# Interleaving short and long score rows in the first attention of a post-norm layer, with a new map of PSUM banks

**Trace summary.** One profiled execution on the slowest core, in us unless ns is written; L12 is line 12 of the kernel. 1 busy time (PEld: TensorE's weight loads), 2 busy tenths in 40 slices (PEclk: granted clock), 3 DMA queues, 4 the chain that ended last, 5 costly groups with the idle time before them and its releaser, 6 DMA issues.

```text
span 2564.7 us, 35892 instructions; the slowest of 8 cores (2510.3 to 2564.7 us)
## 1 busy us (share of the span) xinstructions
PE 2371.1 (92%) x11072; PEld 1074.5 (42%) x11072; DVE 1524.5 (59%) x2640; ACT 745.8 (29%) x1449; POOL 411.8 (16%) x635
## 2 busy tenths in 40 slices
PE   4867799899889999899999999899999999999998
PEld 1334443344334444344444444434444444444443
DVE  2467555788778883547775222368877777613344
ACT  3467512565555661004442000011221221200000
POOL 5765500000000000101111100001111111110000
PEclk9888899999999999899999999999999999999999
DMA  9989894999998988968999588949986665687666
GB/s 158 156 184 154 138 247 123 134 169 151 151 149 154 165 153 150 193 147 130 187 173 206 94 169 157 129 58 147 159 166 97 88 90 85 84 161 160 140 153 200
DMA packets 464938, 378.92 MB, mean 148 GB/s; under 512 B 334064, under 2 KB 362736, under 8 KB 462448
## 3 DMA queue, kind: packets, MB, share of 16 engines
q0 software_dynamic: 77424, 168.39, 44.9%
q1 hardware_dynamic: 387328, 208.24, 37.1%
HBM read 399.68 MB, written 65.01 MB: 181 GB/s over the span
## 4 chain that ended last, share of the span: by engine, by line
PE 70%; DMA 13%; DVE 5%; issue 5%; SPq 3%; ACT 2%; POOL 2%; DVEq 0%; ACTq 0%; POOLq 0%
PE SC L1178 7%; PE SA L1178 7%; PE SD L1178 5%; PE SA L1233 5%; PE SB L1178 5%; PE SD L1233 5%; PE SC L1233 5%; PE SB L1233 5%; PE SD L1117 5%; DMA PTo<-PGo 3%; DMA PTo<-P 3%; PE SC L1117 3%; SPq L593 3%; PE SC L1035 2%; DMA dw<-wd 2%
## 5 line engine op out<-in xcount | busy, mean ns | idle before, releaser
L1557 DVE TENSOR_REDUCE nmx<-SA 128x1 f32<-128x1024 f32 (+1 forms) x176 | 181.9, 1037 | 39.1 <-PE SA L1007 31.2
L1351 ACT ACTIVATE P<-SA,nmx 128x1024 bf16<-128x1024 f32 x128 | 142.7, 1114 | 156.2 <-DVE nmx L1557 153.6
L1557 DVE TENSOR_REDUCE nmx<-SB 128x1 f32<-128x384 f32 (+7 forms) x176 | 132.5, 758 | 47.1 <-PE SB L1013 46.0
L1626 DVE TENSOR_SCALAR dw<-dw 128x2048 bf16<-128x2048 bf16 x40 | 27.7, 693 | 211.1 <-DMA dw<-wd 211.1
L1515 ACT COPY zt<-SA 128x512 f32<-128x512 f32 x8 | 4.7, 586 | 478.7 <-PE SA L1233 474.3
L1117 PE MATMUL SD<-yT,gw 128*128 128x512 f16 x512 | 136.7, 394 | 1.4 <-DMA yT<-y1b 1.4
L1117 PE MATMUL SD<-yT,uw 128*128 128x512 f16 x512 | 131.0, 381 | 0.0
L914 POOL DMA_DIRECT2D a_0a<-wg x128 | 68.0, 533 | 385.7 <-PE SA L1178 221.5
L1178 PE MATMUL SA<-ys_m,a_0a 128*128 128x512 f16 x512 | 121.5, 380 | 2.1 <-ACT zt L1400 2.1
L1178 PE MATMUL SA<-yT,a_0a 128*128 128x512 f16 x512 | 121.8, 381 | 0.3 <-DVE zt L1686 0.3
L1178 PE MATMUL SC<-yT,a_1a 128*128 128x512 f16 x512 | 120.9, 379 | 0.3 <-DVE zt L1686 0.3
(11 more groups left out here) (281 smaller groups left out, 4701.9 us busy)
## 6 DMA issues: line engine op xcount, KB each, us to landing
a_0a<-wg POOLq DMA_DIRECT2D x128, 256.0 KB, 5.2
a_1a<-wu POOLq DMA_DIRECT2D x128, 256.0 KB, 6.8
dwf<-wd POOLq DMA_DIRECT2D x43, 512.0 KB, 7.5
dw<-wd POOLq DMA_DIRECT2D x40, 512.0 KB, 9.5
z_d<-zy SPq DMA_DIRECT2D x72, 256.0 KB, 5.8
rl<-z_d SPq DMA_DIRECT2D x72, 256.0 KB, 8.3
zy<-y_d SPq DMA_DIRECT2D x64, 256.0 KB, 8.7
gw<-wg POOLq DMA_DIRECT2D x24, 512.0 KB, 6.9
```

What stands on the lines that cost most here:

```text
L1351: s.activation(probs(h, i)[:, k0:k1], score_bank(st)[:, 0:k1 - k0], AF.Exp, bias=nmx[:, g % 4, c, i % 4:i % 4 + 1], accum_out=lsum[:, g % ...
L1557: v.tensor_reduce(nmx[:, g % 4, c, i % 4:i % 4 + 1], score_bank(st)[:, 0:k1 - k0], AX.X, ALU.max, negate=True).then_inc(vM, 1)
L1626: v.tensor_scalar(buf[:, :], buf[:, :], -128.0, None, ALU.add).then_inc(vWd, 1)
```

**Old kernel.**

| | us |
|---|---|
| median of the timed runs | 2589.7 (2578.95 to 2639.01) |
| the profiled execution's own time | 2566.26 |
| its span on the slowest core | 2564.7 |
| TensorE busy over the span | 2371.1 (92%) |
| VectorE busy | 1524.5 (59%) |
| ScalarE busy | 745.8 (29%) |
| GpSimd busy | 411.8 (16%) |
| 220 to 250 us (inside the first attention): TensorE, VectorE, ScalarE, GpSimd busy of 30.0 | 19.88, 23.79, 22.95, 21.99 |

**Reference program.**

```python
# 16 heads, 2048 tokens, width 2048, head size 128, causal
c_kv, x_dq = x @ W_dkv, x @ W_dq                    # (2048, 128) each
k_rope = rope(x @ W_kr)
q_nope, q_rope = x_dq @ W_qc[h], rope(x_dq @ W_qr[h])
k_nope, v = c_kv @ W_uk[h], c_kv @ W_uv[h]
score = q_nope @ k_nope.T + q_rope @ k_rope.T       # per head
out = softmax(causal(score) / sqrt(128)) @ v
x = layernorm(x + concat(out) @ W_o)
gate, up = silu(x @ Wg.T), x @ Wu.T                 # 5632 wide, weights stored as integers
x = layernorm(x + (gate * up) @ Wd.T)
```

**Modification.** The list of steps of a head changes from rows 0 to 7 to 0, 4, 1, 5, 2, 6, 3, 7. The short rows go to the single banks 0 and 1 in turn, the long rows to the bank pairs SB and SC in turn, so that every step waits for the exponential four steps earlier. The last row of a head's short group is now step 6 of 8 and not step 3 of 8; everything that is counted from a group's last row (reciprocals, products with the latents, head outputs) moves with it by the program's own formulas. The first output projection tile is placed at two steps after the last but one group's products end (its head output comes right before it), and no longer directly ahead of the last group's first product.

```diff
@@ -90,9 +90,7 @@
 
 
 
-
-BANK_SINCE = (3, 4, 4, 5, 5, 4, 3, 3)
-STEPS = [(h, i, 0) for h in range(NH) for i in range(8)]
+STEPS = [(h, i, 0) for h in range(NH) for i in (0, 4, 1, 5, 2, 6, 3, 7)]
 NS0 = len(STEPS)
 STEPS += [(h, i, c) for h in range(NH) for i in range(8, 16) for c in range(2)]
 NSTEP = len(STEPS)
@@ -416,8 +414,8 @@
                 return SP4[s % 2]
             i = STEPS[s][1]
             if i < 4:
-                return SP4[i // 2][:, (i % 2) * 512:(i % 2) * 512 + 512]
-            return SP4[(2, 0, 1, 2)[i - 4]]
+                return BK[i % 2]
+            return SP4[1 + i % 2]
 
         def value_bank(g):
             return BK[6 + g % 2] if g < NG0 else BK[4]
@@ -998,8 +996,8 @@
                     t.wait_ge(vX, 28)
                 elif late:
                     t.wait_ge(aE, s - 1)
-                elif h > 0 or i > 4:
-                    t.wait_ge(aE, s - BANK_SINCE[i] + 1)
+                elif s >= 4:
+                    t.wait_ge(aE, s - 3)
                 diag = k1 == (i + 1) * 128
                 for a in range(k0, k1, 512):
                     b = min(a + 512, k1)
@@ -1268,9 +1266,9 @@
                 for g in range(NG0):
                     if OUT0[g] + 2 == s:
                         head_values(g)
+                if OUT0[NG0 - 2] + 2 == s:
+                    out_projection(0)
                 for g, kb in AV0.get(s, ()):
-                    if (g, kb) == (NG0 - 1, 0):
-                        out_projection(0)
                     values(g, kb)
             for ti in range(1, 8):
                 out_projection(ti)
```

**Forecast.** It took the first attention to be bound by the long group's buffer loop, no engine being full: 2589.7 us plus 22 (17 for the loop, 5 at the stage's end), less a few for faster transposes, gave 2608 us, range 2587 to 2630.

**Effect.** Run time went up by 1.3%.

The changed kernel took 2612.6 us (median; 2583.37 to 2967.42) against 2586.6 us for the kernel before in the same runs (2551.93 to 2880.42). The ratio is 1.0134, 95% interval 1.0097 to 1.0172, which is 25 to 44 us. The long upper ends of both spreads are executions in which the cores of one die or of both had a lower clock; the ratios leave them out.

A forecast was written before the change was run, and what follows sets the result against it.

The forecast's parts named there:

- no engine is full; a loop through the buffers of the long group sets the pace: First attention: row 4 waits for the transpose of two heads before; 18.0 us per two heads, engines idle the last 3.0.
- the loop grows by 2.4 us a turn, 17 us in all: Long group's loop: three short rows add about 1.75 us, the short group's scaling about 0.7; seven turns in 16 heads.
- the deeper score buffers save nothing: First attention: no gain from deeper score buffers, since the waits for ScalarE come from the same buffer-loop stall.
- at the end of the stage TensorE waits for the last landing, 5 us more: First attention's end: TensorE takes the last group's first products before the projection, so waits for the last transpose: about 5 us.
- the lost cover: First attention's end: output projection tile 0 no longer runs while the last transpose lands; about 5 us more.
- a few us off: First attention: deduction of a few us if the transposes, issued farther from each other, get faster.
- its strongest way to a faster kernel: First attention: 9.0 us from issue to landing shrink by 3, short transpose no longer queuing between long ones; about 2585 us.

**Why the prediction was right, and where its terms were off.**

**The main cause.** The change made the kernel 1.34% slower, mainly because it lengthened the loop through the two buffers of the long group (rows 4 to 7). A long group's first exponential may start only when the transpose of two heads earlier has landed, and that transpose can start only when row 7 is done and scaled. The new order puts three short rows between row 4 and row 7. In the mean this part of a turn grew from 4.58 to 7.26 us and the whole turn from 19.1 to 22.2 us, and seven turns make 21.8 us (core 7). With a third long buffer in both kernels, fifteen heads took 125.65 us in the old order and 126.22 in the new, and not 142.38 and 166.55 (core 0): of the 24.2 us that the new order cost in these heads, 23.6 went away with the loop. The rest of the loss is at the end of the stage: from the last turn to the first output projection matmul it took 11.6 us more.

**The step "no engine is full; a loop through the buffers of the long group sets the pace": right.** The third buffer alone, in the kernel before, took 16.7 us out of the fifteen heads, and the kernel's ratio was 0.9928 (0.9864 to 0.9993). One reading in that step was wrong: the forecast had all engines standing still for the last 3.0 us of the turn that it read. ScalarE did, and TensorE for all but the first 0.7 us, but VectorE worked for the first 1.9 us of it (until 248.07) and GpSimd to its end, first on the long group, then on the short one (core 7, kernel before):

```profile
245.56 2.10 POOL L819 TENSOR_SCALAR PGo<-PGo,nrm 128x896 bf16<-128x896 bf16 x2
247.64 2.05 POOL L819 TENSOR_SCALAR PGe<-PGe,nrm 128x128 bf16<-128x128 bf16 x4
```

This changes nothing in the sum. The turn that the forecast read, 18.0 us, was also a short one; the mean was 19.1.

**The step "the loop grows by 2.4 us a turn, 17 us in all": right in mechanism, too small.** It grew by 3.1 us, 21.8 in all. The three short exponentials were sized right, at about 1.8 us. The short group's scaling ahead of the long group's was forecast at 0.7 us; it came to 0.5 in the mean, as VectorE reached the long group's reciprocal sooner. The term that was missing is ScalarE's wait for row 7's maximum, which grew by 0.84 us a turn in the mean and stood at about 1.4 us from head 6 on. Row 7's scores stand in TensorE's order behind a head output that waits for ScalarE's own cast (0.41 us in the turn read closely), then four products, and all this runs just after the standstill, at a granted clock of 0.50. The same work took 2.10 us there and 1.26 in the next head at 1.00, where ScalarE waited only 0.60 us. With the head outputs one step later the wait after a standstill fell to 0.58 us and in the other heads to nothing, but the turn stayed at 22.2 us on core 7: the products then waited for VectorE's copy of that output, and the reciprocal came late.

**The step "the deeper score buffers save nothing": not contradicted, and not tested alone.** The new order and the new banks were never run apart. With the loop widened in both kernels, fifteen heads were not faster with them (126.22 against 125.65 us).

**The step "at the end of the stage TensorE waits for the last landing, 5 us more": right in mechanism, the stretch was mis-sized.** From row 4 of head 14 to the first output projection matmul it took 31.9 us and not 20.3, so 11.6 more on core 7. Of this, 3.4 come before head 15 begins: head 14's longer way from row 4 to row 7, which the forecast did not count after its seventh turn. TensorE's wait for the landing is 3.8 us; eight products, a head output and its copy follow before the projection can start. With the last group's products put back behind the projection tile, this stretch shrank by 2.8 us on core 0 and 4.8 on core 7, so the 5 us was about right for the lost cover alone. The kernel's ratio was then 1.0096 (1.0037 to 1.0156), which is not resolved from 1.0134. The rest, some 4 us, goes with the order: row 3, the last of the short group, now comes at step 6 of head 15 and not at step 3, so the sums and head outputs before the projection are late too. That part is read from the trace and was not run by itself.

**The stage's start gave back 1.3 us**, which was not in the sum: row 4 of head 0 starts right after row 0 (1.18 us after it and not 2.46).

**The transposes did not get faster.** The forecast took a few us off for this, and its strongest way to a faster kernel had each land 3 us sooner. From the issue to the row 4 that it releases took 9.84 us before and 9.77 after in the mean of seven turns, so neither came. The 2585 us of that way also left out the 5 us at the stage's end that the forecast itself counted; with them it would have been 2590. The transposes that the loop waits for are issued beside a load of a W_o block, with the short group's transpose already out of the way.

**Part of the closeness is luck.** The median of 2612.6 us lies 5 us above the forecast of 2608, and inside its range. But the forecast loss was 18 us (17 and 5, less a few), and the trace has 21.8, 11.6 and -1.3; the ratio times 2586.6 us is 35 us, nearly twice the forecast. The two medians, over all executions, differ by only 26 us, and the kernel before came out 3 us faster than the 2589.7 us that the forecast began from.

**What to carry to other kernels.**

When a stage waits at regular places for a buffer, write down the loop: from the buffer's first write, over the last write, the pass over it and its transfer, to the next first write. An order that spreads a group's writes apart lengthens that loop by all that is put between them, even if no engine does more work, and more depth in PSUM is no way round it, as the loop runs through SBUF; here it showed no gain. The Trainium skill, "Perfetto Trace Analysis", Optimization Strategy, says that the same gap repeating on the engine that should be busy can mean too few buffers; the trace agrees for SBUF, with seven waits of 2.8 to 5.2 us in the kernel before (ScalarE on core 7, with TensorE idle behind it) and none for these buffers with a third one.

**What the runs showed of the hardware.**

The same transpose of 3328 elements per partition kept SyncE's queue busy for 6.5 to 9.0 us when a load of a W_o block (512 KB) was issued beside it, and for 3.8 to 4.9 us without one, on the eight cores of the kernels before and after. The loads go with the even heads, but head 14 has none, and its transpose took 3.8 to 4.2 us. From issue to landing two transposes after the change took 9.1 us with a load and 6.0 without (core 7). Timeline of SyncE's queue and GpSimd, core 1 of the changed kernel:

```profile
250.78 7.02 SPq L580 DMA_TRANSPOSE PTo<-PGo  x1
...
259.45 4.28 SPq L580 DMA_TRANSPOSE PTo<-PGo  x1
```

```profile
250.60 0.58 POOL L752 DMA_DIRECT2D wob<-wo  x1
```

All seven waits of ScalarE for a long transpose are in even heads, whose transposes had this load beside them. No run moved the loads, so what the loop would gain without them is open.

The clock that TensorE was granted followed the standstills. By windows of core 7 (busy time of TensorE, weight loads, VectorE, ScalarE, GpSimd; granted clock, DMA share, GB/s), first the changed kernel with two long buffers, then with three:

```profile
200.00:250.00 50.00, 27.09 (x188) 16.84 (x186) 33.47 (x58) 32.93 (x85) 29.65 (x42) 0.90 0.76 120
```

```profile
200.00:250.00 50.00, 31.34 (x252) 20.73 (x252) 42.34 (x73) 41.37 (x109) 35.86 (x50) 1.00 1.03 173
```

With two buffers and a standstill of some 5 us in every second head the mean clock was 0.90 of 2.4 GHz; with three and no such standstill it was 1.00. In the two standstills looked at, the clock fell at the end and was low after it: where TensorE of the changed kernel stood until 238.8 us it was still 1.00 from 236.0 to 238.5, then 0.50 from 240 to 242 with TensorE at work again, and 1.00 in the next head (249.9 to 251.2). Where it stood until 260.6 us it was 1.00 from 258 to 259, 0.74 from 259 to 260 and 0.50 from 260 to 262. After the standstill the two score matmuls of row 6 took 0.76 us, one head later 0.54.
